# Normalising local attention bank by bank, with one joining operation for the rope and the state cast on ScalarE

**Profiler page.** One profiled execution on the slowest core, in us unless ns is written; L12 is line 12 of the kernel. 1 busy time (PEld: TensorE's weight loads), 2 busy tenths in 40 slices (PEclk: granted clock), 3 DMA queues, 4 the chain that ended last, 5 costly groups with the idle time before them and its releaser, 6 DMA issues.

```text
span 1711.1 us, 48415 instructions
## 1 busy us (share of the span) xinstructions
PE 1513.9 (88%) x17754; PEld 1229.7 (72%) x17754; DVE 1459.9 (85%) x2978; ACT 1293.4 (76%) x3832; POOL 1310.2 (77%) x1546
## 2 busy tenths in 40 slices
PE   4788889889889999989989899999989899899987
PEld 3667677677767767767777777877766667678776
DVE  8788997888879879989888899988987979888885
ACT  2587768678867888778788877987875687787894
POOL 7899994557857988987889986989831779879890
PEclk9899999889989999999999999999999899999999
DMA  5101112110211101101010030001212002001000
GB/s 140 38 20 26 32 36 59 49 54 21 63 45 29 26 11 53 48 27 55 20 27 20 20 97 25 23 17 45 82 45 97 11 20 63 20 19 24 23 17 14
DMA packets 49635, 66.75 MB, mean 39 GB/s; under 512 B 8146, under 2 KB 32252, under 8 KB 49404
## 3 DMA queue, kind: packets, MB, share of 16 engines
q1 hardware_dynamic: 49404, 63.66, 13.8%
HBM read 22.75 MB, written 15.73 MB: 22 GB/s over the span
## 4 chain that ended last, share of the span: by engine, by line
POOL 31%; DVE 30%; PE 22%; ACT 9%; issue 8%; POOLq 0%; ACTq 0%; DVEq 0%
POOL sums L1238 11%; POOL parts L1228 8%; DVE parts L1617 7%; POOL parts L1242 7%; PE bank L1702 6%; ACT probs L1310 5%; DVE neg_full L1496 4%; DVE sums L1624 3%; DVE neg_max L1496 3%; POOL sums L1235 2%; PE bank L1752 2%; PE bank L1934 2%; PE bank L1889 2%; DVE probs L1526 2%; DVE normal L1563 2%
## 5 line engine op out<-in xcount | busy, mean ns | idle before, releaser
L1228 POOL TENSOR_TENSOR parts<-parts 128x256 f32<-128x256 f32 x512 | 388.7, 785 | 133.8 <-DVE parts L1617 132.5
L1238 POOL TENSOR_TENSOR sums<-sums,neg_half 128x8 f32<-128x8 f32 x256 | 434.8, 1699 | 21.3
L1310 ACT ACTIVATE probs<-bank,neg_max 128x128 f32<-128x128 f32 x1024 | 365.0, 415 | 65.5 <-DVE neg_max L1496 63.7
L1617 DVE TENSOR_TENSOR parts<-bank,rope 128x1024 f32<-128x1024 f32 x256 | 308.5, 1216 | 34.9 <-ACT squares L1368 33.2
L1242 POOL TENSOR_TENSOR parts<-parts,sums 128x512 f32<-128x512 f32 x256 | 282.3, 1103 | 37.9 <-POOL sums L1238 1.7
L1310 ACT ACTIVATION_READ_ACCUMULATOR probs<-bank,neg_max 128x1 f32 x1024 | 259.9, 255 | 0.0
L1934 PE MATMUL bank<-ident,parts 128*128 128x128 f32 x1024 | 165.2, 287 | 56.9 <-POOL parts L1242 50.6
L1368 ACT ACTIVATE squares<-bank 128x512 f32<-128x512 f32 x256 | 157.5, 625 | 52.1 <-PE bank L1702 29.9
L1702 PE MATMUL bank<-wqkv_hi,h_hi 128*128 128x512 f32 x384 | 182.0, 474 | 8.6 <-DVE h_lo L1606 5.0
L1934 PEld LDWEIGHTS bank<-ident,parts 128*128 128x128 f32 x1024 | 120.0, 145 | 91.6 <-issue 65.3
L1526 DVE TENSOR_TENSOR probs<-probs,prob_inv 128x1024 f32<-128x1024 f32 x128 | 174.2, 1361 | 4.4
(11 more groups left out here) (147 smaller groups left out, 3821.4 us busy)
## 6 DMA issues: line engine op xcount, KB each, us to landing
between<-val SPq DMA_DIRECT2D x192, 128.0 KB, 2.4
laid_dram<-halves SPq DMA_DIRECT2D x96, 128.0 KB
stacked_q<-laid_dram SPq DMA_DIRECT2D x16, 512.0 KB, 6.3
stacked_k<-laid_dram SPq DMA_DIRECT2D x16, 512.0 KB, 4.1
x_sb<-in_L_attn_x_dram SPq DMA_DIRECT2D x16, 128.0 KB, 2.5
out_dram<-x_sb SPq DMA_DIRECT2D x16, 128.0 KB, 1.8
laid_dram<-plain SPq DMA_DIRECT2D x8, 128.0 KB
raw_qkv<-in_L_ffn_wqkv_dram SPq DMA_DIRECT2D x3, 256.0 KB, 4.2
```

The costliest lines, as they stand in the source:

```text
L1228: last = nc.gpsimd.tensor_tensor(joined[:, :, dst], joined[:, :, dst], sines[:, :, src], ALU.add)
L1238: nc.gpsimd.tensor_tensor(sums[:, u], sums[:, u], neg_half[:], ALU.pow).then_inc(sems["pool_step"], 1)
L1310: last = nc.scalar.activation(probs[:, u, block:block + wide].rearrange("p b j -> p (b j)"), bank[:, at:at + P * wide], ACT.Exp, bias=neg_ ...
L1617: nc.vector.tensor_tensor(parts[:, u].rearrange("p o (h d) -> p o h d", d=LOCAL_D), bank[:].rearrange("p (o h d) -> p o h d", o=1, d=LOCAL ...
```

**Old kernel.**

- time, median of 3: 1718.89 us (1711.01 to 1722.75)
- the profiled execution's own time: 1712.97 us
- its span: 1711.1 us
- PE busy: 1513.9 us (88%)
- DVE busy: 1459.9 us (85%)
- ACT busy: 1293.4 us (76%)
- POOL busy: 1310.2 us (77%)
- PE weight loads: 1229.7 us (72%), beside the matmuls

**Task.**

```python
def _layer(x, ...):                                   # local block, 8 heads of 64, window 64
    q, k, v = split(shift_token(x) @ wqkv)
    q, k = l2norm(q) * qs, l2norm(k) * ksc
    q, k = rotary_xpos(q, k)                          # q*cos*scale + rotate_half(q)*sin*scale
    sim = q @ k^T over the window before and the own one, masked
    x = x + (softmax(sim) @ v) @ wo
    h = layernorm(shift_token(x)) * lg + lb
    a, g = split(h @ w1 + b1)
    return x + (a * gelu(g)) @ w2 + b2

x = x + 0.5 * ffn(layernorm(x))                       # ffn: two of these layers
x = x + full_attention(layernorm(x))                  # 16 heads of 8, causal
x = x + 0.5 * ffn(layernorm(x))
```

**Patch.**

- Step N is gone. X has a third part: after the exponentials of its bank, which ScalarE now writes back into the PSUM bank itself, DVE takes the reciprocals of that bank's four row sums and multiplies the bank into `probs`. The bank is released by this product and no longer by the exponentials. T transposes the four blocks of its own X, and its copy writes them to the places that the sums read.
- The rope join is one POOL operation that reads the sines with the order of the two halves reversed, where there were two.
- The cast of a state in SPLIT is done by ScalarE; DVE keeps the subtraction.
- The durations and priorities that the scheduler uses are others, so that the order of all engines is laid out anew.

```diff
 PASSES = {
-    "SPLIT": [(DVE, 0.87)], "WO": [(PE, 1.65), (DVE, 0.88)],
+    "SPLIT": [(ACTE, 0.27), (DVE, 0.47)], "WO": [(PE, 1.65), (DVE, 0.88)],
...
-STRETCH = 2.402
-PATIENCE = (0.0, 0.0, 0.141, 0.692)
+STRETCH = 2.4003
+PATIENCE = (0.0, 0.0, 0.143, 0.722)
...
     if kind == "X":
-        return [(DVE, 0.61)] if is_full(ph) else [(DVE, 0.61), (ACTE, 1.4)]
-    if kind == "N":
-        return [(DVE, 1.42)]
+        return [(DVE, 0.61)] if is_full(ph) else [(DVE, 0.61), (ACTE, 1.38), (DVE, 0.83)]
...
                 for x in exps_of(unit):
                     wait(x, 0, scores_of(x))
                     wait(x, 1, x, 0)
-                    wait(unit, 0, x)
+                    wait(x, 2, x, 1)
                 for x in turned_for(unit):
-                    wait(x, 0, unit)
+                    wait(x, 0, ("X",) + x[1:])
...
-            "QF": "halves_ready", "T": "turned_copied", "V": "heads_copied", "X": "probs_ready", "Y": "exps_ready"}
+            "QF": "halves_ready", "T": "turned_copied", "V": "heads_copied", "X": "probs_scaled", "Y": "exps_ready"}
...
-                joined = parts[:, u, 0].rearrange("p (h d) -> p h d", d=LOCAL_D)
-                sines = parts[:, u, 1].rearrange("p (h d) -> p h d", d=LOCAL_D)
-                hd = LOCAL_D // 2
-                for half in range(2):
-
-                    dst, src = slice(hd * half, hd * (half + 1)), slice(hd * (1 - half), hd * (2 - half))
-                    last = nc.gpsimd.tensor_tensor(joined[:, :, dst], joined[:, :, dst], sines[:, :, src], ALU.add)
-                last.then_inc(sems["rope_joined"], 1)
+                joined = parts[:, u, 0].rearrange("p (h o d) -> p h o d", o=2, d=LOCAL_D // 2)
+                sines = parts[:, u, 1].rearrange("p (h o d) -> p h o d", o=2, d=LOCAL_D // 2)
+                nc.gpsimd.tensor_tensor(joined, joined, sines[:, :, ::-1], ALU.add).then_inc(sems["rope_joined"], 1)
...
-                    act.wait_ge(sems["probs_turned"], later("probs_turned", turned_for(before)))
-
-                blocks = [(4 * c + 2 * (k % 2) + t, 4 * c + 2 * (k % 2) + t, 1) for c in range(2) for t in range(TILES)]
-                at = 0
-                for block, row, wide in blocks:
-                    last = nc.scalar.activation(probs[:, u, block:block + wide].rearrange("p b j -> p (b j)"),
-                                                bank[:, at:at + P * wide], ACT.Exp, bias=neg_max[:, u, row:row + 1],
+                    act.wait_ge(sems["probs_scaled"], later("probs_scaled", exps_of(before)))
+
+                for n, row in enumerate(4 * c + 2 * (k % 2) + t for c in range(2) for t in range(TILES)):
+                    scores = bank[:, P * n:P * (n + 1)]
+                    last = nc.scalar.activation(scores, scores, ACT.Exp, bias=neg_max[:, u, row:row + 1],
                                                 accum_out=prob_sum[:, u, row:row + 1])
...
+            def split_state(step):
+
+                s, before = step[1], SPLIT_BEFORE[step]
+                whole = last_step({"STATE", "W2"}, step)
+                name = "state_set" if whole[0] == "STATE" else "state_ready"
+                act.wait_ge(sems[name], count(name, whole))
+                if before is not None:
+                    act.wait_ge(sems["bank_filled"], later("bank_filled", readers(before)))
+                nc.scalar.activation(h_hi[SPLIT_OF[step]][:], state[s][:, 0:T], ACT.Copy).then_inc(sems["high_ready"], 1)
...
             def scale_probs(step):
-                _, s, ph, n = step
-                u = PROBS_OF[step]
-                dve.wait_ge(sems["probs_ready"], later("probs_ready", exps_of(step)))
-                nc.vector.reciprocal(prob_inv[:, u], prob_sum[:, u]).then_inc(sems["vector_step"], 1)
+
+                _, s, ph, k = step
+                unit, bank = unit_of(step), banks[BANK_OF[step]]
+                u, before = PROBS_OF[unit], PROBS_BEFORE[unit]
+                rows = "p (c k t) -> p c k t"
+                inverses = prob_inv[:, u].rearrange(rows, c=2, k=2)[:, :, k % 2]
+                dve.wait_ge(sems["probs_ready"], count("probs_ready", step))
+                if before is not None:
+                    dve.wait_ge(sems["probs_turned"], later("probs_turned", turned_for(before)))
+                nc.vector.reciprocal(inverses, prob_sum[:, u].rearrange(rows, c=2, k=2)[:, :, k % 2]).then_inc(sems["vector_step"], 1)
                 dve.wait_ge(sems["vector_step"], count("vector_step", step))
-                nc.vector.tensor_tensor(probs[:, u], probs[:, u],
-                                        prob_inv[:, u].rearrange("p (r o) -> p r o", o=1).to_broadcast([P, BLOCKS, P]),
+                nc.vector.tensor_tensor(probs[:, u].rearrange("p (c k t) j -> p c k t j", c=2, k=2)[:, :, k % 2],
+                                        bank[:].rearrange("p (c t j) -> p c t j", c=2, t=TILES),
+                                        inverses.rearrange("p c (t o) -> p c t o", o=1).to_broadcast([P, 2, TILES, P]),
                                         ALU.mult).then_inc(sems["probs_scaled"], 1)
...
-                    nc.vector.tensor_copy(h_hi[h][:], state[s][:, 0:T]).then_inc(sems["vector_step"], 1)
-                    dve.wait_ge(sems["vector_step"], count("vector_step", step))
+                    dve.wait_ge(sems["high_ready"], count("high_ready", step))
+                    h = SPLIT_OF[step]
...
-                pe.wait_ge(sems["probs_scaled"], count("probs_scaled", unit_of(step)))
-                blocks = [4 * (k % 2) + n for n in range(4)]
+                pe.wait_ge(sems["probs_scaled"], count("probs_scaled", ("X",) + step[1:]))
+                blocks = [4 * c + 2 * (k % 2) + t for c in range(2) for t in range(TILES)]
```

More of the change, by code:

```diff
@@ L127 @@
 PASSES = {
-    "SPLIT": [(DVE, 0.87)], "WO": [(PE, 1.65), (DVE, 0.88)],
+    "SPLIT": [(ACTE, 0.27), (DVE, 0.47)], "WO": [(PE, 1.65), (DVE, 0.88)],
     "LNH": [(PE, 0.24), (DVE, 0.69), (POOL, 1.04)], "LNX": [(DVE, 0.7), (POOL, 1.06)], "NORM": [(DVE, 0.68)],
     "LNT": [(PE, 0.27), (ACTE, 0.3), (DVE, 0.34)], "STATE": [(PE, 0.3), (ACTE, 0.79)],
-    "W1": [(PE, 0.74), (ACTE, 0.36), (DVE, 0.4)], "W2": [(PE, 1.3), (DVE, 1.01)], "OT": [(PE, 0.24), (ACTE, 0.28)], "WOF": [(PE, 0.45), (DVE, 0.36)],
-    "XB": [(POOL, 0.75)], "MT": [(DVE, 0.33), (PE, 0.5), (DVE, 0.6)], "Y": [(ACTE, 0.49)],
+    "W1": [(PE, 0.78), (ACTE, 0.36), (DVE, 0.4)], "W2": [(PE, 1.3), (DVE, 1.01)], "OT": [(PE, 0.24), (ACTE, 0.28)], "WOF": [(PE, 0.45), (DVE, 0.36)],
+    "XB": [(POOL, 0.75)], "MT": [(DVE, 0.45), (PE, 0.45), (DVE, 0.6)], "Y": [(ACTE, 0.49)],
     "XADD": [(PE, 0.28), (DVE, 0.34)], "VAL": [(PE, 0.75), (ACTE, 0.49)], "VALF": [(PE, 0.66), (ACTE, 0.28)],
-    "Q": [(PE, 0.79), (ACTE, 0.49), (DVE, 1.14), (DVE, 0.6), (POOL, 1.44), (POOL, 3.3)], "R": [(PE, 0.42), (ACTE, 0.49)],
-    "QF": [(PE, 0.85), (ACTE, 0.72), (DVE, 0.79)], "T": [(PE, 0.48), (ACTE, 0.49)]}
+    "Q": [(PE, 0.82), (ACTE, 0.49), (DVE, 1.14), (DVE, 0.6), (POOL, 1.18), (POOL, 3.2)], "R": [(PE, 0.4), (ACTE, 0.49)],
+    "QF": [(PE, 0.85), (ACTE, 0.72), (DVE, 0.79)], "T": [(PE, 0.46), (ACTE, 0.49)]}
 HANDOVER = (0.2, 0.16, 0.12, 0.08)
@@ L144 @@
 SPREADING = 14.5
-START_AT = (-121.9, -139.2, -470.9, -221.7, 26.8, 15.6, 156.0, 341.5, 1107.4, 1138.3, 844.1, 816.0, 1110.0, 957.4,
-            589.5, 1090.6)
-STRETCH = 2.402
-PATIENCE = (0.0, 0.0, 0.141, 0.692)
-DUE = {('E', 0, True): 8.09, ('FOLD', 0, False): 289.87, ('FOLD', 1, False): -164.92, ('LNH', 0, False): -141.54,
-       ('LNH', 1, False): -194.04, ('LNH', 2, False): -106.71, ('LNT', 0, False): 72.83, ('LNT', 1, False): 234.15,
-       ('LNT', 2, False): -12.96, ('LNX', 0, False): -103.68, ('LNX', 1, False): 296.77, ('MASKS', 0, False): 231.08,
[13 rows of a table removed]
@@ L167 @@
-PHASE_DUE = {0: 182.82, 1: -6.03, 2: 167.39, 3: -434.45, 4: -60.35, 5: -113.13, 6: -10.79, 7: -63.79, 8: 211.88, 9:
-             -209.71, 10: 76.37}
-LATER = {(0, 0): 16.68, (0, 1): 536.4, (0, 2): 196.56, (0, 3): -40.19, (0, 4): 5.22, (0, 5): 128.73, (0, 6): 58.39,
[26 rows of a table removed]
[L197 to L202, removed]
[8 rows of a table removed]
-         -59.07, ('V', 15, 5, 2): 768.7, ('VAL', 4, 2, 0): -42.92, ('VAL', 5, 6, 1): 865.72, ('VAL', 10, 6, 0):
[7 rows of a table removed]
+START_AT = (-125.7, -142.7, -471.3, -241.3, 19.3, 14.9, 159.1, 340.5, 1100.5, 1138.1, 839.4, 854.7, 1114.0, 951.3,
+            606.9, 1103.9)
@@ new lines @@
+STRETCH = 2.4003
+PATIENCE = (0.0, 0.0, 0.143, 0.722)
+DUE = {('E', 0, True): 66.22, ('FOLD', 0, False): 308.36, ('FOLD', 1, False): -319.43, ('LNH', 0, False): -214.97,
+       ('LNH', 1, False): -254.74, ('LNH', 2, False): -148.01, ('LNT', 0, False): 87.56, ('LNT', 1, False): 291.34,
+       ('LNT', 2, False): -44.08, ('LNX', 0, False): -99.26, ('LNX', 1, False): 300.09, ('MASKS', 0, False): 233.77,
[13 rows of a table added]
+PHASE_DUE = {0: 186.54, 1: -36.25, 2: 148.34, 3: -469.99, 4: -69.09, 5: -137.31, 6: -30.22, 7: -102.6, 8: 215.08, 9:
```

(64 more changed lines are left out.)

**Outcome.** New time over old: 0.9881, so faster.

| | before | after |
|---|---|---|
| time, median | 1718.18 us (4 runs) | 1694.94 us (4 runs, 1691.46 to 1698.36) |
| ratio | | 0.9881, 95% interval 0.9853 to 0.9909 |
| span of the profiled execution | 1711.1 us | 1689.7 us |
| PE busy | 1513.9 | 1513.6 |
| DVE busy | 1459.9 | 1446.1 |

The ratio and its interval are the comparison's own, over all runs; the quotient of the two medians would be 0.9865. PE's work is unchanged, so the 21 us of the span came out of its idle time (197 to 176 us). POOL lost 108 us of work.

The account below looks back on a forecast made before the run. No single engine bounds it: streams wait in turn for POOL's rope work, DVE and PE. About half of the join's 41 us ceiling survives: 1719 - 22 = 1697 us, range 1664 to 1727; chance 0.53 of over 1% faster.

Parts of the forecast that it names:

- The join falls from 1570 to about 1103 ns, POOL loses 120 us.: POOL's rope step: one join over 512 elements replaces two of 785 ns, priced by the same-size scaling product, over 256 steps.
- About half of the 41 us should survive.: Join's 137 us of the chain, 30% less, gives a 41 us ceiling; about half survives, the rest becoming DVE and PE waits.
- 0 to 18 us lighter: DVE: normalising products 156 to 174 us against 174, reciprocals 25 us more, cast of the states 26 us less.
- 26 us more: ScalarE gains 64 casts of about 0.4 us, 26 us, and has room at 76%.
- Finer waits: Transposes wait for their own bank, not the unit, taking one exponential group and half a product off each unit's latency.
- The strongest way to the other side: Extra hold starves scores, new order delays rope products, small DVE operations (25 us) lie on the chain: near 1740 us.
- The longer hold: A scores bank stays held for product and handover, about 0.7 + 0.3 us x 256 = 256 bank-us, 2%.

**Why the prediction came out right, and where its reasons were wrong.**

The forecast was 1697 us and the time is 1694.94, from 1718.18; the direction and the size were right. The agreement is in part luck. The forecast took 120 us off POOL by the single join and let 22 us of that through to the time; the join took off 36 us, and 18 us of time hung on it. POOL's total came near the forecast only because another part of the change, to which no such effect was given, relieved POOL too.

**Main cause of the outcome.** In the order that the changed kernel lays out, the single join carries the gain: with the two joins put back and everything else of the change in place, the time was 0.998 of the kernel before, against 0.988 with the single join. Of the three places where it was tried it pays only there. Added alone to the kernel before, the single join gave 0.998 (0.995 to 1.001); added to another order of the old operations it gave 0.994 where that order with two joins had given 0.990, with intervals that overlap. The gain is thus one of the join together with the rest of the change, not of the operation by itself.

**What stays open.** Which part of the rest makes the join pay: the new order or the bank as the product's source. The old order with the bank as the source was not run, nor was an order laid out for the changed kernel with two joins. Open too is how much of the 1.2% the cheaper operations would bring in equally good orders. One of two searched orders of the old operations, with no operation changed, reached 0.990, and the other 1.002. Two orders of the changed kernel, neighbours, gave 0.988 and 0.990. With a scatter of 1% among orders of similar planned length, one order of each kernel cannot say that the cheaper operations alone are worth 1.2%.

**"The join falls from 1570 to about 1103 ns, POOL loses 120 us."** The join takes 1288 ns. The scaling product of the same size was a poor price for it: the two have the same elements and other access patterns. The single join relieved POOL of 36 us in the changed kernel and of 39 us in the kernel before. The 2 x 785 ns of the profile before also held waiting: by the medians two joins take 1464 ns and the single one 1282. This is the term that was mis-sized, by a factor of three.

**What the prediction did not have.** It took the normalising product as DVE's affair alone. Reading the bank, it no longer holds up POOL: with two joins POOL was busy for 1238 us in the changed kernel against 1310 before, 72 us less, though every POOL operation was then the same. Neither the order nor the cast did this. In two other orders of the old operations POOL was busy for 1304 and 1314 us; with the changed kernel's operations under the old priorities, and with the cast back on DVE, it stayed at 1201 and 1203; and with the product in two halves that still read SBUF it was 1294. Together the join and this relief make 108 us where 120 was forecast. The sign was in the trace before: the product's 1361 ns and the scaling product's 1103 ns were means over medians of 1226 and 1043 ns, with tails to 2119 and 2085 ns. These 72 us by themselves brought little time: with them, and without the single join, the kernel ran at 0.998.

**"About half of the 41 us should survive."** The ceiling was the join's share of the chain, 8% of the span, times the part saved. In the kernel before the real join took 1317 ns and saved 16% of its time, 253 of 1570 ns, by which the ceiling is 22 us; about 3 us of that came (ratio 0.998, with an interval from 8 us faster to 1 us slower). POOL's share of the chain fell from 31 to 21% with it, and the shares of DVE and PE rose from 30 to 34 and from 22 to 25%: other paths were nearly as long. Part was given back in DVE, which grew by 13 us in its operations with sources in SBUF, and POOL's own wait for DVE's rope parts grew by 15 us. In the changed kernel the same 36 us of POOL were worth 1.0% of the time, about 18 us. There DVE's busy time is the same with one join and with two (1446.1 and 1446.3 us), the product being out of POOL's way; that this is why the join pays there fits the rows and was not isolated, since the order differs too.

**DVE "0 to 18 us lighter".** It is 14 us lighter. The product is 177 us (forecast 156 to 174), the reciprocals cost 18 more (25), the cast took 26 away (26). These make only 5 us. The times of all DVE groups add up to 1550 us before and 1547 after; busy time fell further because neighbouring records overlap a little, busy time counts that once, and with 192 more operations it came to 101 us instead of 91. **ScalarE "26 us more"**: 32, of which the cast is 27.6. The cast's place did not set the time: with it back on DVE, 25 us more work there, the kernel was 0.2% slower, inside the interval.

**Finer waits.** The prediction named them and gave them no term of the sum. Splitting the old product in two, each transposing step waiting for its half, gave 0.995 although DVE worked 26 us more. That is some 8 us, more than the single join was worth in that order.

**"The strongest way to the other side": banks held longer and a new order that delays.** The longer hold is hardly visible: apart from the transposes, PE waited some 11 us in all for the product in the changed kernel. The order can cost far more than the forecast's 1740 us: all the cheaper operations under the old priorities ran in 1825 us, 6.3% slower than before. The prediction had no means to tell from the trace before which kind of order would come, and its range held by that luck as well.

**What to carry to other kernels.**

- Where a fixed order ties all engines together at 75 to 90% busy, do not credit an operation with the time that its change and a new order brought together. Run the single edit in both orders: here the join was worth 0.2% in one and 1.0% in the other, and orders alone differed by 1%.
- A share of the chain is a ceiling, not a forecast: when the work on it is shortened, see which path takes over. Here POOL's share fell by 10 points and the time by 0.2%.
- Compare the median and the mean of a DVE operation that reads two SBUF operands beside a busy POOL. Here a mean 11% over the median, with a long tail, was waiting, and an operand left in PSUM removed it for DVE and 72 us of POOL's busy time with it.
- Price a new operation by one with the same access pattern, not only with the same number of elements.

**What the runs showed of the hardware.**

- The same 512-element product on DVE took 690 to 695 ns every time with its operand in PSUM, and 677 to 1574 ns (median 692, mean 852) with it in SBUF, while POOL worked.
- One POOL addition over 512 elements with the halves read in reverse order took 1257 ns at the shortest, 1282 as the median; two over 256 took 708 and 732 each. Joining them saved 12% of two medians.
- ScalarE's exponentials took 378 ns as the median (330 at the shortest) writing into their own PSUM bank, and 408 (356) writing to SBUF. The Trainium skill, page "ScalarE: Activation LUTs", section "Step-by-step: what each stage is for", says that PSUM is the lower-latency destination for ScalarE; the trace agrees, by about 30 ns for 128 columns.
